# Four edits to a two-layer graph network on one core: the ranking of edges in quarters, a layer norm with four slots, the attention rounds in another order, and half of the expert sums on TensorE

## What was changed

Four edits. (1) In `bin_second` the mask and the predicated copy are issued as four instructions of 256 columns each; the scan stays whole. (2) The layer norm before the attention uses four tile slots and eight PSUM banks, and the multiplication by `W_gat` follows two tiles behind. (3) In the second loop `messages` is cut in two: the part up to the exponent's argument (`logits`) is issued ahead of `select`, ScalarE makes the exponentials of a round ahead of its PSUM copies, and the turns use four banks without waiting between them. (4) For the tiles with t % 4 of 2 or 3 (24 of 49), ScalarE makes four diagonal matrices of gates, TensorE multiplies them with the experts' outputs into one PSUM bank, and VectorE adds that bank to `xs`; the other 25 tiles are as before.

```diff
+            def member_of(i, h):
+                for w in pieces:
+                    v.tensor_scalar(members2[i % 3][:, w], hi[:, w], iota_r[:, col(h)], None, ALU.is_equal)
+            def take_rank(i):
+                for w in pieces:
+                    v.copy_predicated(rank[:, w], members2[i % 3][:, w], scans2[i % 2][:, w])
...
-                pe.wait_ge(S("ln_xt"), 3 * NT + t - 1)
-                m = te_.transpose(pb[t % 2][:, h * P:h * P + P], xn[:, t % 2, h * P:h * P + P], ident[:, :])
+                pe.wait_ge(S("ln_xt"), 3 * NT + t - 3)
+                m = te_.transpose(pb[t % 4][:, h * P:h * P + P], fin_slots[t % 4][:, h * P:h * P + P], ident[:, :])
...
             with act.Fori(0, NIT2 - 2, 1) as n:
-                weights(n)
+                weights(n + 1)
                 selT(n + 2)
...
-                    if g >= 2:
-                        pe.wait_ge(S("gb_selT"), n * NG + (g - 1))
...
                     sum_parts(n - 1, 1 - b)
+                    logits(n + 1, 1 - b, q + b)
                     select(n + 2, b, n + 3)
-                    messages(n + 1, 1 - b, q + b)
+                    messages(n + 1, 1 - b)
...
+            for j, u in enumerate(on_pe):
+                for e in range(NX):
+                    ins = a.activation(gate_diag[:, j % 4, e, :], ident[:, :], ACT.Copy, scale=gates[:, u, e:e + 1])
+                ins.then_inc(S("gate_diag"), 1)
...
+                for e in range(NX):
+                    m = te_.matmul(pb[j % 4][:, 0:D], gate_diag[:, j % 4, e, :], y_in[:, u % HELD, e, :],
+                                   start=(e == 0), stop=(e == NX - 1))
+                m.then_inc(S("y_mixed"), 1)
...
+                        dve.wait_ge(S("y_mixed"), j + 1)
+                        v.tensor_tensor(xs[:, u, :], xs[:, u, :], pb[j % 4][:, 0:D], ALU.add)
```

More of the change, by code:

```diff
@@ L216, in build @@
         a_res8 = cut(tabf, NT * 12 + RING * 38 + 64 + RING // 2 * C20 + RING * C20, [NT, 8])
+        turned = (0, 1, 6, 7)
         lo_half = cut(ringf, 1160, [T2], BF16)
@@ L240, in build @@
         BATCH = 4
+        on_pe = [t for t in range(NT) if t % BATCH >= 2]
+        gate_diag = sel[:, :, :].rearrange("p s n -> p (s n)").rearrange("p (i e n) -> p i e n", i=4, e=NX)
         y_in = cut(r_ax, 0, [HELD * NX, D]).rearrange("p (t e) n -> p t e n", t=HELD)
@@ L263, in tiles, with y_landed @@
             body(NT - 1, NT - 1, 0, False, True)
+        def y_landed(eng, late):
+            i = (late - HELD) // BATCH
+            n = len(range(HELD + i * BATCH, min(HELD + (i + 1) * BATCH, NT)))
+            eng.wait_ge(S(f"y_in{i % 2}"), 16 * NX * (BATCH * (i // 2) + n))
         def col(v):
@@ L516, in bin_second @@
             bin_offsets(dve, 2)
+            pieces = [bass.ds(i * (J2 // 4), J2 // 4) for i in range(4)]
+            def member_of(i, h):
[4 more added lines that the diff above has]
+                    v.copy_predicated(rank[:, w], members2[i % 3][:, w], scans2[i % 2][:, w])
             with dve.Fori(0, NT // SEVEN, 1) as c:
-                v.tensor_scalar(members2[0], hi, iota_r[:, col(c * SEVEN)], None, ALU.is_equal)
+                member_of(0, c * SEVEN)
                 dve.drain()
@@ L521, in bin_second @@
                     if i:
-                        v.copy_predicated(rank, members2[(i - 1) % 3], scans2[(i - 1) % 2])
+                        take_rank(i - 1)
                     v.tensor_tensor_scan(scans2[i % 2], on, members2[i % 3], off[:, col(c * SEVEN + i)],
@@ L525, in bin_second @@
                     if i + 1 < SEVEN:
-                        v.tensor_scalar(members2[(i + 1) % 3], hi, iota_r[:, col(c * SEVEN + i + 1)], None,
-                                        ALU.is_equal)
+                        member_of(i + 1, c * SEVEN + i + 1)
                     dve.drain()
-                v.copy_predicated(rank, members2[(SEVEN - 1) % 3], scans2[(SEVEN - 1) % 2])
+                take_rank(SEVEN - 1)
                 dve.drain()
@@ L1048, in _ @@
                     gc_relu(layer, t)
-            ln_scalar(act, 3)
+            root_scalar(act, "ln", sm[:, 2, 0:NT], sm[:, 0, 0:NT], 4)
+            for t in range(NT):
+                act.wait_ge(S("ln_turned"), 3 * NT + t + 1)
+                a.copy(xtile(t), pb[t % 4][:, 0:D]).then_inc(S("ln_xt"), 1)
             act.wait_ge(S("tab2"), 16)
@@ L1140, in selT @@
                     a.copy(a_selT[:, g * GRP:g * GRP + GRP, :].rearrange("p s n -> p (s n)"),
-                           pb[g % 2][:, :].bitcast(BF16)[:, 0:GRP * P]).then_inc(S("gb_selT"), 1)
+                           pb[turned[g]][:, :].bitcast(BF16)[:, 0:GRP * P]).then_inc(S("gb_selT"), 1)
             def weights(n):
@@ L1147, in _ @@
             selT(1)
+            weights(0)
             with act.Fori(0, NIT2 - 2, 1) as n:
-                weights(n)
+                weights(n + 1)
                 selT(n + 2)
-            weights(NIT2 - 2)
             weights(NIT2 - 1)
@@ L1155, in _ @@
             a.activation(s_e, s_d, ACT.Exp).then_inc(S("sc_exp"), 1)
+            act.wait_ge(S("gates"), 1)
+            for j, u in enumerate(on_pe):
+                if j >= 4:
+                    act.wait_ge(S("y_mixed"), j - 3)
+                for e in range(NX):
+                    ins = a.activation(gate_diag[:, j % 4, e, :], ident[:, :], ACT.Copy, scale=gates[:, u, e:e + 1])
+                ins.then_inc(S("gate_diag"), 1)
         def mm2(out_, slot, rhs, n, last=True, start=True):
@@ L1398, in gt @@
                 pe.wait_ge(S("ln_xt"), 3 * NT + t + 1)
-                if t > 1:
-                    pe.wait_ge(S("gt_dve"), t - 1)
+                if t > 3:
+                    pe.wait_ge(S("gt_dve"), t - 3)
                 for h in range(2):
-                    m = te_.matmul(pb[2 + t % 2][:, 0:16], xt[:, t, h, :], a_wg[:, h, :], start=(h == 0), stop=(h == 1))
+                    m = te_.matmul(pb[4 + t % 4][:, 0:16], xt[:, t, h, :], a_wg[:, h, :], start=(h == 0), stop=(h == 1))
                 m.then_inc(S("gt_mm"), 1)
@@ L1405, in _ @@
                 pe.wait_ge(S("ln_normed"), 3 * NT + t + 1)
-                if t > 1:
-                    pe.wait_ge(S("ln_xt"), 3 * NT + t - 1)
-                for h in range(2):
-                    m = te_.transpose(pb[t % 2][:, h * P:h * P + P], xn[:, t % 2, h * P:h * P + P], ident[:, :])
-                m.then_inc(S("ln_turned"), 1)
-                if t:
-                    gt(t - 1)
+                if t > 3:
+                    pe.wait_ge(S("ln_xt"), 3 * NT + t - 3)
+                for h in range(2):
+                    m = te_.transpose(pb[t % 4][:, h * P:h * P + P], fin_slots[t % 4][:, h * P:h * P + P], ident[:, :])
+                m.then_inc(S("ln_turned"), 1)
+                if t > 1:
+                    gt(t - 2)
+            gt(NT - 2)
             gt(NT - 1)
@@ L1490, in turn @@
                 for g in range(NG):
-                    if g >= 2:
-                        pe.wait_ge(S("gb_selT"), n * NG + (g - 1))
                     for c in range(GRP):
-                        m = te_.transpose(pb[g % 2][:, :].bitcast(BF16)[:, c * P:c * P + P],
+                        m = te_.transpose(pb[turned[g]][:, :].bitcast(BF16)[:, c * P:c * P + P],
                                           a_sel[b][:, g * GRP + c, :], a_ident)
@@ L1533, in _ @@
             weighted(NIT2 - 1, 1)
+            pe.wait_ge(S("y_held"), 16 * NX * HELD)
+            for j, u in enumerate(on_pe):
+                pe.wait_ge(S("gate_diag"), j + 1)
+                if u >= HELD:
+                    y_landed(pe, u)
+                if j >= 4:
+                    pe.wait_ge(S("y_mix_added"), j - 3)
+                for e in range(NX):
+                    m = te_.matmul(pb[j % 4][:, 0:D], gate_diag[:, j % 4, e, :], y_in[:, u % HELD, e, :],
+                                   start=(e == 0), stop=(e == NX - 1))
+                m.then_inc(S("y_mixed"), 1)
         @block.vector
@@ L1877, in gt_row @@
                 dve.wait_ge(S("gt_mm"), t + 1)
-                v.tensor_copy(a_rows[:, t, 0:16], pb[2 + t % 2][:, 0:16]).then_inc(S("gt_dve"), 1)
+                v.tensor_copy(a_rows[:, t, 0:16], pb[4 + t % 4][:, 0:16]).then_inc(S("gt_dve"), 1)
             dve.wait_ge(S("w_gat"), 16 * 6)
             for t in range(NT):
-                if t > 1:
-                    dve.wait_ge(S("ln_turned"), 3 * NT + t - 1)
-                v.tensor_scalar(xn[:, t % 2, :], xs[:, t, :], one(mean, t), one(rstd, t),
+                if t > 3:
+                    dve.wait_ge(S("ln_turned"), 3 * NT + t - 3)
+                v.tensor_scalar(fin_slots[t % 4], xs[:, t, :], one(mean, t), one(rstd, t),
                                 ALU.subtract, ALU.mult).then_inc(S("ln_normed"), 1)
[L1885 to L1888, removed]
+                if t > 3:
+                    gt_row(t - 4)
+            for t in range(NT - 4, NT):
+                gt_row(t)
             dve.drain()
@@ L1958, in select, with logits @@
```

(38 more changed lines are left out.)

## What the kernel has to compute

```python
h = (x_flat @ W_gat).reshape(M, HEADS, NUM_EXPERTS)
a_src = (h * att_src).sum(-1)
a_dst = (h * att_dst).sum(-1)
e = jax.nn.leaky_relu(a_src[src] + a_dst[dst], negative_slope=0.2)
e_max = jax.ops.segment_max(e, dst, num_segments=M)
ee = jnp.exp(e - e_max[dst])
denom = jax.ops.segment_sum(ee, dst, num_segments=M)
alpha = ee / (denom[dst] + 1e-16)
msg = h[src] * alpha[:, :, None]
agg = jax.ops.segment_sum(msg, dst, num_segments=M).reshape(M, HEADS * NUM_EXPERTS) + b_gat
scores = _layernorm(agg, ln_gamma, ln_beta).reshape(M, HEADS, NUM_EXPERTS).mean(1)
...
for ei in range(NUM_EXPERTS):
    g = jnp.where(topk_i == ei, w, 0.0).sum(-1)
    hh = jax.nn.gelu(x @ W1[ei] + b1[ei], approximate=False)
    out = out + g[..., None] * (hh @ W2[ei] + b2[ei])
```

## Baseline

| what | value |
|---|---|
| time, median of 3 executions | 11295.55 us (11294.36 to 11301.52) |
| profiled execution: its own time, its span | 11297.26 us, 11295.6 us |
| busy share of the span: PE, DVE, ACT, POOL | 61%, 52%, 19%, 70% |
| chain that ended last, by line: POOL L638, L894, L576 | 17%, 8%, 7% |
| scatter of the first list, L576 `bins<-big` | 782 issues, 1074 ns each, 365.0 us idle before them |
| scatter of the second list, L576 `bins<-pay` | 1024 issues, 978 ns each, 372.6 us idle before them |
| ranking, second list: scan L523, mask L526, predicated copy L522 | 2341, 728 and 1295 ns each, once per tile |
| layer norm of the last part: L1409 turns on PE | 49 tiles; PE idle before them 8.6 us in all, ended by DVE L1883 |
| second loop: first and last start of L1956, 65 rounds apart | 10496.80 and 11150.76 us |
| gated sum L2069 | 196 operations, 480 ns each |

### One profiled run, no edit

How to read it: one execution, slowest core, us unless ns; L and a number is a source line. 1 busy time by engine, 2 the same in 40 slices (tenths; PEclk the granted TensorE clock), 3 DMA queues, 4 the chain that set the end, 5 groups by cost and what they waited for, 6 DMA issues and landing times.

```text
span 11295.6 us, 159746 instructions
## 1 busy us (share of the span) xinstructions
PE 6868.3 (61%) x32485; PEld 5093.8 (45%) x32486; DVE 5861.0 (52%) x15795; ACT 2145.9 (19%) x6393; POOL 7903.0 (70%) x8521
## 2 busy tenths in 40 slices
PE   0840355594977555655565566556555699999342
PEld 0320233352634555655565555555555645554331
DVE  9542355525044555555555555555555555555667
ACT  0310233311225000100010001001000155555221
POOL 5777777777776777777777777777777477777332
PEclk9975677766989777877787778778777799999555
DMA  0320233300010333433343334334333322222102
GB/s 24 128 79 1 75 104 105 105 6 9 1 29 10 105 105 105 122 105 105 105 122 105 105 109 118 105 104 122 105 105 105 83 37 40 41 40 45 58 21 82
DMA packets 484944, 868.80 MB, mean 77 GB/s; under 512 B 178413, under 2 KB 316505, under 8 KB 478297
## 3 DMA queue, kind: packets, MB, share of 16 engines
q0 software_dynamic: 333248, 671.98, 22.1%
q1 hardware_dynamic: 151576, 195.51, 5.2%
HBM read 731.10 MB, written 135.82 MB: 77 GB/s over the span
## 4 chain that ended last, share of the span: by engine, by line
POOL 33%; issue 26%; PE 22%; DVE 11%; DVEq 4%; DMA 2%; ACT 1%; SPq 1%; POOLq 0%; ACTq 0%
POOL ring L638 17%; POOL ring L894 8%; POOL bins L576 7%; PE pb L1371 6%; PE pb L1161 3%; PE pb L1195 3%; DVE big L1842 2%; DVE big L1591 2%; PE pb L1291 2%; PE pb L1382 2%; PE pb L1282 2%; DVEq L1580 1%; DVE sel L1956 1%; DVE sel L656 1%; PE pb L1494 1%
## 5 line engine op out<-in xcount | busy, mean ns | idle before, releaser
L1371 PE MATMUL pb<-sel,ring 128*128 128x128 f32 x16640 | 2959.6, 352 | 2122.0 <-issue 1573.9
L1371 PEld LDWEIGHTS pb<-sel,ring 128*128 128x128 f32 x16640 | 2749.0, 258 | 2336.4 <-issue 1727.1
L638 POOL DMA_INDIRECT ring<-featA,idx x2496 | 2369.7, 949 | 803.2 <-issue 747.5
L1842 DVE TENSOR_TENSOR big<-big,pb 128x256 f32 x4160 | 1754.1, 422 | 2259.4 <-issue 1220.1
L638 POOL DMA_INDIRECT ring<-featB,idx x1664 | 1580.9, 950 | 535.0 <-issue 497.8
L894 POOL DMA_INDIRECT ring<-rows,idx x1120 | 1057.0, 944 | 448.9 <-issue 339.8
L656 DVE TENSOR_SCALAR sel<-iota_r,tab 128x128 f32<-128x128 f32 x5008 | 1142.5, 315 | 312.1 <-issue 304.3
L576 POOL DMA_INDIRECT bins<-pay x1024 | 1001.7, 978 | 372.6 <-issue 372.6
L1010 ACT COPY idx<-tab 128x4 int32 (+1 forms) x1040 | 202.2, 195 | 4840.4 <-PE pb L1371 4840.4
L576 POOL DMA_INDIRECT bins<-big x782 | 839.5, 1074 | 365.0 <-issue 288.0
L1195 PE MATMUL pb<-ring,sel 128*128 128x257 f32 x1664 | 593.1, 519 | 746.8 <-issue 448.2
(11 more groups left out here) (396 smaller groups left out, 7333.7 us busy)
## 6 DMA issues: line engine op xcount, KB each, us to landing
hr<-big SPq DMA_DIRECT2D x49, 1024.0 KB, 3.9
ring<-featA,idx POOLq DMA_INDIRECT x2496
ring<-featB,idx POOLq DMA_INDIRECT x1664
ye<-xn SPq DMA_DIRECT2D x196, 128.0 KB
big<-ye SPq DMA_DIRECT2D x196, 128.0 KB, 3.1
ring<-rows,idx POOLq DMA_INDIRECT x1120
bins<-pay POOLq DMA_INDIRECT x1024
ag<-ring SPq DMA_DIRECT2D x70, 208.0 KB, 2.0
```

What stands on the lines that cost most here:

```text
L638: nc.gpsimd.indirect_dma_start(dst_of(s), None, table, bass.IndirectOffsetOnAxis(ap=idx[:, s, :], axis=0)).then_inc(S(f"{ph}_got{g}"), 16)
L1371: m = te_.matmul(sums(s)[:, h * P:h * P + P], ring[:, s, h * P:h * P + P], sel[:, s, :], start=True, stop=True)
L1842: v.tensor_tensor(o, o, sums(s), ALU.add)
```

## Measured

Change in run time: -0.48%.

The changed kernel takes 11237.75 us (median of 5, 11236.44 to 11239.05) against 11295.2 us before; the ratio is 0.9952, with a 95% interval of 0.9939 to 0.9965. It is faster by 57 us, where 166 us were forecast, and its time lies above the predicted range, which ended at 11190 us.

A forecast was written before the change was run, and what follows sets the result against it. The second loop was the largest term, with GpSimd binding at about 8.4 us a round. Loop -115, ranking -25, end -20 and layer norm -6 us summed to -166 us: 11128 us, between 11045 and 11190.

The forecast's parts named there:

- The loop: Second loop: the new order fills both VectorE waits, a round falls from 10.06 to about 8.4 us, -115 us.
- GpSimd binding at 8.4 us a round: Second loop: GpSimd's adds, the time between them and one stretched add set about 8.4 us a round.
- VectorE alone at 7.3: Second loop: with logits and select put into its two waits, VectorE alone would need about 7.3 us a round.
- The ranking: Scatter of the first list: shorter copies and masks give GpSimd back a third of some 70 us lost, -25 us.
- The sums at the end: Kernel's end: half the tiles on TensorE, a four-tile batch from 7.2 to about 4.7 us; loads limit it, -20 us.
- The layer norm: Layer norm: gains at most TensorE's 8.6 us of idle time, counted as -6 us.
- The way to a longer time: Second loop: VectorE blocks all eight GpSimd adds, 12.5 us a round, kernel near 11410 us; slower given 0.03.

## Review

### Why the prediction was wrong

The main cause: in the loop of 70 attention rounds the change took away two waits of VectorE and got a third in their place. TensorE loads the next tile numbers into registers ahead of the sums that VectorE's select waits for, and this ring kept the round at 9.76 us, after 10.06. With that one line moved behind the sums, and nothing else, the changed kernel takes 11095.32 us and no longer 11237.75, at 7.49 us a round. Moved alone in the kernel before, with none of the four edits, it gives 62 us. What the change did gain, 57 us, comes mostly from the ranking in quarters (31 us, when it is the only edit), then from the loop (17.5 us in the trace) and the sums on TensorE (12 us more when they go back to VectorE).

- *The loop: 115 us forecast, 17.5 measured.* This step failed. It said that VectorE alone would need 7.3 us a round and that GpSimd would bind at 8.4 us, and it did not ask what TensorE does in a round. It took the wait of 1.04 us before the select as time that other work of VectorE could fill. But the select waited for sums that TensorE started late: the timeline before already had TensorE idle for 2.8 to 3.3 us before them, part of it ended by "issue" (the two rows below), and in the kernel before the chain that ended last had 0.74 and 1.24 us of "issue" ahead of them. VectorE's logits, put into the wait, did not move the sums. Once the exponentials no longer bound, the ring of sums, select, turns, copies, node values and register loads was the longest. In the rounds read, TensorE stands 2.84 to 3.35 us in the register loads, more than the 1.88 us that the exponentials had cost; 0.27 us are left of it when the loads come behind the sums.

```profile
10505.47 0.98 PE L1514 MATMUL pb<-tab,sel 128*128 128x60 bf16 x16 [2.83 <-DVEq L1979]
10515.79 0.98 PE L1514 MATMUL pb<-tab,sel 128*128 128x60 bf16 x16 [3.34 <-issue]
```

(Timeline of the kernel before, TensorE's sums of two rounds.)

- *GpSimd binding at 8.4 us a round, VectorE alone at 7.3.* GpSimd never bound. The forecast put the 2.1 us by which the select stretches one add on top of GpSimd's adds and register loads; without that hold these take about 6.4 us (an estimate: eight adds of 0.22 us, 0.23 us apart, and 2.86 to 3.18 us of loads). In the changed kernel no add is stretched. With the line moved, most of the select falls into GpSimd's loads, one add is stretched to 1.1 to 1.4 us and not to 2.3, and VectorE fills the round of 7.49 us with its own work, waiting no more than 0.2 us a round for any other engine. So the 7.3 us for VectorE alone was nearly right, but the kernel as changed did not reach it.
- *The ranking: 25 us forecast.* The mechanism held and the size nearly: the scan of 2.34 us stays whole and still holds GpSimd, 31 issues in 50 us after 25, and the scatter ends 22.3 us earlier. By itself the edit gives 31 us; some 8 us of that come later, in two passes of unchanged code, which the forecast did not have.
- *The sums at the end: 20 us forecast, 9.7 in the trace, 12 by time.* The mechanism was named, the issuing of the loads with the stores behind them, but it was given too little weight: 104 loads still took 50.59 us to issue. With one load for each late tile instead of four, 26 in all, the stretch takes 71.2 us and no longer 82.3.
- *The layer norm: up to 8.6 us of TensorE's idle time, 6 counted, nothing measured.* The 8.6 us were read as idle time spread over the tiles. They were one wait, ahead of the first tile: the timeline before has TensorE's first turn with 8.63 us of idle time, the one after has 8.94. After it TensorE runs on almost without a gap in both.

```profile
8959.68 1.09 PE L1409 MATMUL pb<-ident,xn 128*128 128x128 f32 x4 [8.63 <-DVE xn L1883]
```

```profile
8925.07 1.09 PE L1436 MATMUL pb<-ident,xn 128*128 128x128 f32 x4 [8.94 <-DVE xn L1921]
```

(Timelines of TensorE, before first, then after; in brackets the idle time and what ended it.)

- *The way to a longer time*, all eight adds of GpSimd blocked for half a microsecond each, did not come: in the changed kernel they take 0.22 us. Nor did it come with the line moved, where VectorE hardly pauses: one add a round is held.
- *The arithmetic.* 70 times 1.7 is 119 and not 115, and 166 us off 11295.55 are 11129.6 and not 11128 us; both are small beside the miss.

### What to carry to other kernels

A wait that names an engine asks a second question: why was that engine late? Idle time of it that ended in "issue", ahead of the work that others wait for, means its own queue, and loads of loop indices into registers belong behind every piece of work that does not use them. Before several engines are reordered, the ring of each, register loads included, is added up, not only that of the busiest; and an idle sum in a table is first split into its single waits. An engine whose work is stretched by another's need not be the one that binds: the test is whether anyone waits for it.

### What the runs showed of the hardware

Loading eight indices costs an engine's queue far more than the load itself: 592 ns for the load, then eight register operations of about 146 ns, one about every 0.3 us, and 2.84 to 3.35 us in all from TensorE's last product to its next. GpSimd pays the same: 2.86 and 3.18 us between its rounds of adds. The Trainium skill ("DMA: Bandwidth & Descriptors", section "Latency and other measured facts") puts the floor of such a load at about 600 ns; the 592 ns of this trace agree.

An indirect DMA that GpSimd began while VectorE's scan ran stood until the scan's end: 1.89 us instead of 0.96, ending 0.8 us after the scan. An add of GpSimd that began beside a select in the kernel before took 2.31 us instead of 0.22 and ended 0.08 us after the select, at 10508.98 and 10508.90; those of 1.09 and 1.39 us with the line moved ended as close behind theirs. Operations on one tensor did not hold GpSimd: between 400 and 450 us of the kernel before VectorE was busy for 38.9 us with comparisons and reductions, and 38 indirect DMAs were issued, as against 36 to 39 in each 50 us from 500 to 700 us, where VectorE stood idle. The Trainium skill ("SBUF — State Buffer", section "SBUF: two separate sides") says that VectorE in a two-port mode, or with two inputs from SBUF against a GpSimd operation that reads SBUF, and GpSimd take a shared pair of ports for a whole instruction, and that the other then stands. The scan here, and the add of 2.31 us beside a select of 2.29 us in the kernel before, agree.

In the traces of the five kernels with the ranking in quarters, the first add of the first graph convolution comes 6 to 13 us earlier than the earlier end of the scatter explains; in the kernel before with only the one line moved it comes at 3666.4 us, after 3666.1. In the changed kernel most of this arises in two unchanged passes. In the first, about 125 us long before and 122 after, TensorE's mean granted clock in the 20 us around the start was 0.60 before the change and 0.79 after it, on its way from the lower level to the upper (0.50 is 1.2 GHz, 1.00 is 2.4 GHz), with TensorE busy for 15.4 and 15.8 of these 20 us. In the second, a layer norm of 117 and 111.5 us beside GpSimd's scatter, VectorE's idle time before its normalizations fell from 27.4 to 22.2 us. Why an earlier start does this was not tried.
